# Local attention over eight cores: full-height head-pair matmuls, or 64-row matmuls of single heads

**Profiler page.** How to read it: one execution, slowest core, us unless ns; L and a number is a source line. 1 busy time by engine, 2 the same in 40 slices (tenths; PEclk the granted TensorE clock), 3 DMA queues, 4 the chain that set the end, 5 groups by cost and what they waited for, 6 DMA issues and landing times.

```text
span 460.2 us, 14767 instructions; the slowest of 8 cores (457.9 to 460.2 us)
## 1 busy us (share of the span) xinstructions
PE 429.6 (93%) x5275; PEld 357.2 (78%) x5275; DVE 411.5 (89%) x958; ACT 398.0 (87%) x746; POOL 314.6 (68%) x349
## 2 busy tenths in 40 slices
PE   3687789999999999999999999999999999999984
PEld 1354567878987888888888897888888888888863
DVE  2898899999998999999999999999999999999634
ACT  3764478999989999999999999999999999999961
POOL 2594777976586886497796488778579767665400
PEclk9999799999999999999999999999999999999999
DMA  4704331534331536033338125236306312311300
GB/s 102 253 0 145 82 88 48 138 94 163 64 96 43 137 94 204 26 94 85 103 84 227 36 61 163 61 101 175 82 21 172 86 34 60 95 39 45 95 4 23
DMA packets 22456, 42.84 MB, mean 93 GB/s; under 512 B 4976, under 2 KB 8176, under 8 KB 21744
## 3 DMA queue, kind: packets, MB, share of 16 engines
q1 hardware_dynamic: 22384, 41.90, 33.3%
HBM read 17.65 MB, written 0.26 MB: 39 GB/s over the span
## 4 chain that ended last, share of the span: by engine, by line
PE 78%; ACT 5%; issue 5%; POOL 4%; DVE 4%; DMA 2%; SPq 1%; POOLq 0%; ACTq 0%; DVEq 0%
PE b_sim L573 10%; PE b_pv L626 9%; PE b_proj L642 9%; PE b_proj L602 8%; PE b_c L602 5%; PE b_o L602 4%; PE b_o L589 3%; PE b_o L591 3%; PE b_o L590 3%; PE b_c L666 3%; PE b_o L675 3%; PE b_proj L589 2%; PE b_o L666 2%; PE b_proj L591 2%; PE b_proj L590 2%
## 5 line engine op out<-in xcount | busy, mean ns | idle before, releaser
L902 POOL TENSOR_TENSOR qn<-ropec,ropes 128x512 f32<-128x512 f32 x96 | 122.6, 1285 | 6.5 <-DVE ropes L1090 6.3
L907 POOL TENSOR_TENSOR qn<-qn,rinv 128x512 f32<-128x512 f32 x96 | 98.4, 1044 | 9.0 <-DVE rinv L968 8.8
L1096 DVE TENSOR_REDUCE ss<-sq 128x8 f32<-128x512 f32 x96 | 64.4, 676 | 0.4 <-ACT sq L764 0.2
L926 POOL TENSOR_TENSOR xs_lo<-XS,xs_hi 128x128 fp32r<-128x128 f32 x24 | 11.0, 460 | 64.2 <-ACT xs_hi L759 64.1
L852 POOL TENSOR_TENSOR wqkv_lo<-wqkv,wqkv_hi 128x512 fp32r<-128x512 f32 x36 | 46.5, 1295 | 10.1 <-ACT wqkv_hi L724 10.1
L573 PE MATMUL b_sim<-kpair,qT 128*32 128x128 f32 x1536 | 51.9, 275 | 1.0 <-issue 0.7
L626 PE MATMUL b_pv<-vpair,PT 128*32 128x130 f32 x1536 | 52.5, 276 | 0.2 <-ACT PT L803 0.2
L626 PEld LDWEIGHTS b_pv<-vpair,PT 128*32 128x32 f32 x1536 | 39.5, 108 | 12.2 <-issue 12.0
L642 PE MATMUL b_proj<-OT,wo 128*128 128x128 f32 x384 | 47.1, 276 | 0.1
L573 PEld LDWEIGHTS b_sim<-kpair,qT 128*32 128x32 f32 x1536 | 39.8, 109 | 9.3 <-issue 9.3
L642 PEld LDWEIGHTS b_proj<-OT,wo 128*128 128x128 f32 x384 | 44.8, 192 | 0.7 <-ACT OT L808 0.6
(11 more groups left out here) (182 smaller groups left out, 1223.3 us busy)
## 6 DMA issues: line engine op xcount, KB each, us to landing
vpair<-Vt SPq DMA_DIRECT2D x144, 130.0 KB, 2.5
wqkv<-Wqkv SPq DMA_DIRECT2D x5, 1536.0 KB, 7.5
vpair<-Vt SPq DMA_DIRECT2D x72, 65.0 KB, 2.1
wo<-Wo SPq DMA_DIRECT2D x6, 512.0 KB, 3.8
w<-W SPq DMA_DIRECT2D x6, 341.0 KB, 4.4
wqkv<-Wqkv SPq DMA_DIRECT2D x2, 768.0 KB, 8.2
w<-W SPq DMA_DIRECT2D x6, 192.0 KB, 5.2
Pr<-w_out SPq DMA_DIRECT2D x1, 512.0 KB, 9.9
```

The costliest lines, as they stand in the source:

```text
L902: pool.tensor_tensor(qn[:, c, :], ropec[:, n, :], ropes[:, n, :], ALU.add).then_inc(rope_added.sem, 1)
L907: pool.tensor_tensor(heads8(qn[:, c, :]), heads8(qn[:, c, :]), rinv[:, 8 * c:8 * c + 8].unsqueeze(2).broadcast_to([P, 8, DH]), ALU.mult).t ...
L1096: dve.tensor_reduce(ss[:, 8 * c:8 * c + 8], heads8(sq[:, c % 2, :]), AX.X, ALU.add).then_inc(summed.sem, 1)
```

**Old kernel.**

| what | value |
|---|---|
| time, median of 3 runs | 462.3 us (462.19 to 464.13) |
| span of the profiled execution, slowest core | 460.2 us (cores: 457.9 to 460.2) |
| mean granted TensorE clock | 0.990 to 0.996 of full speed |
| TensorE matmul busy | 429.6 us, 93%, 5275 records |
| TensorE weight load busy | 357.2 us, 78% |
| VectorE busy | 411.5 us, 89% |
| ScalarE busy | 398.0 us, 87% |
| GpSimd busy | 314.6 us, 68% |
| chain that ended last | TensorE 78%, ScalarE 5%, issue 5%, GpSimd 4%, VectorE 4% |

**Computes.**

```python
def attn_layer(x, Wqkv, qs, ksc, Wo):
    q, k, v = jnp.split(x @ Wqkv, 3, -1)            # 16 heads of 64
    q, k = l2norm(q) * qs, l2norm(k) * ksc
    q = q * cos * scale + rotate_half(q) * sin * scale
    k = k * cos / scale + rotate_half(k) * sin / scale
    # windows of 32 queries, the keys and values of this window and the one before
    sim = jnp.einsum('bhwie,bhwje->bhwij', bq, bk2) * 8.0
    sim = jnp.where(mask, -jnp.finfo(sim.dtype).max, sim)
    out = jnp.einsum('bhwij,bhwje->bhwie', softmax(sim), bv2)
    return out @ Wo                                  # after joining the heads

def ffn_layer(x, g, bln, W1, b1, W2, b2):
    a, gate = jnp.split((layernorm(x) * g + bln) @ W1 + b1, 2, -1)   # width 2 x 341
    return a * gelu(gate) @ W2 + b2

for i in range(6):
    x = attn_layer(shift_tokens(x), ...) + x
    x = ffn_layer(shift_tokens(x), ...) + x
```

**Change tried.**

- Scores and value products become matmuls of 64 contraction rows, one head each; the head in rows 0 to 63 and the head in rows 64 to 127 take turns in the instruction order, and each half writes a PSUM bank of its own. `kpair` and `vpair` become `kT` (one buffer per sequence) and `vwin`, without the zero blocks. The scores of a unit are one step instead of two.
- The exponential is taken as ScalarE moves the transpose from PSUM to SBUF, so TensorE transposes the shifted scores; the copy `ptc` is gone.
- Keys leave PSUM in one 128-partition copy instead of two of 64.
- `qn`, `Pr`, `PT`, `On`, `xn` and `hm` get two buffers each. The scores have two banks, the filled banks are four.
- The normalisation step `lnt` goes from VectorE to ScalarE.
- The order tables are new, and written for pairs of units, a and b; `Wo` is laid out for the new order of heads.

```diff
-FIRST_SLOTS = 4
+FIRST_PAIR, MIDDLE = 3, range(4, 8)
 ONLY_AT = {"wh": (2, 3), "wl": (2, 3), "rots": (3,)}
 
 
 def program(engine):
 
-    words = [(word, FIRST_SLOTS - 1) for word in FIRST[engine].split()]
-    words += [(word, slot) for slot in range(FIRST_SLOTS, UNITS - 1) for word in ORDER[engine].split()]
-    words += [(word, UNITS - 1) for word in LAST[engine].split()]
+    words = [(word, pair) for pair in MIDDLE for word in ORDER[engine].split()]
+    words = [(word, FIRST_PAIR) for word in FIRST[engine].split()] + words
+    words += [(word, UNITS // 2 - 1) for word in LAST[engine].split()]
     steps = []
-    for word, first in words:
+    for word, pair in words:
         kind, part = word.rstrip("'").split(".")
-        unit = first - word.count("'")
-        if unit >= 0 and (kind not in ONLY_AT or unit % TILES in ONLY_AT[kind] and unit // TILES < DEPTH - 1):
-            steps.append((kind, int(part), unit))
+        unit = 2 * (pair - word.count("'")) + "ab".index(part[1])
+        if 0 <= unit < UNITS and (kind not in ONLY_AT or unit % TILES in ONLY_AT[kind] and unit // TILES < DEPTH - 1):
+            steps.append((kind, int(part[0]), unit))
     assert len(steps) == len(set(steps))
...
-        kpair = sb("kpair", [P, PAIRS, 2, WIN + T])
-        Vt = [sb(f"Vt{i}", [P, 2, PAIRS, DH + 1]) for i in range(2)]
-        vpair = [sb(f"vpair{i}", [P, NW, 2, PAIRS, DH + 1]) for i in range(2)]
+        kT = [sb(f"kT{b}", [P, PAIRS, WIN + T]) for b in range(NB)]
+        Vt = [sb(f"Vt{i}", [P, 4, 4, DH + 1]) for i in range(2)]
+        vwin = [sb(f"vwin{i}", [P, NW, 2, 4, DH + 1]) for i in range(2)]
         mx = sb("mx", [P, 2, 8])
-        Pr = sb("Pr", [P, 2, 512])
-        PT = sb("PT", [P, 2, 512])
+        Pr = [sb(f"Pr{i}", [P, 2, 512]) for i in range(2)]
+        PT = [sb(f"PT{i}", [P, 2, 512]) for i in range(2)]
         rs = sb("rs", [P, 2, 4])
-        On = sb("On", [P, 2, 512])
+        On = [sb(f"On{i}", [P, 2, 512]) for i in range(2)]
         OT = [sb(f"OT{i}", [P, PAIRS, P]) for i in range(2)]
...
-        b_sim = ps("b_sim", [P, 512])
+        b_sim = [ps(f"b_sim{i}", [P, 512]) for i in range(2)]
         b_o = [ps(f"b_o{i}", [P, 512]) for i in range(2)]
-        b_c = ps("b_c", [P, 512])
...
+        def need_all(eng, signal, steps):
+
+            numbers = [signal.at(part, unit) for part, unit in steps if unit >= 0]
+            if numbers:
+                eng.wait_ge(signal.sem, max(numbers))
...
-            def mask_and_scores(unit, hh):
-                _, _, t = place(unit)
-                need(pe, masked, hh, unit)
-                need(pe, tr_copied, 2 + hh, unit)
-                need(pe, tr_copied, hh, unit)
-                for j in range(4):
+            for s in range(2):
+                if b_sim[s] in LA_OUT:
+                    pe.wait_ge(la_added, LA_OUT.index(b_sim[s]) + 1)
+                pe.matmul(b_sim[s][:], ident[:], zero[:].broadcast_to([P, 512]), start=True, stop=False, skip_group_check=True).then_inc(sim_opened, 1)
+
+            def mask_and_scores(unit, _):
+                _, b, t = place(unit)
+                need_all(pe, masked, [(0, unit), (1, unit)])
+                need_all(pe, tr_copied, [(c, unit) for c in range(4)])
+                for m in range(PAIRS):
                     for w in range(NW):
-                        m, k0 = 4 * hh + j, (NW * t + w) * WIN
-                        mm = pe.matmul(b_sim[w * WIN:(w + 1) * WIN, j * P:(j + 1) * P], qT[unit % 2][:, m, w * WIN:(w + 1) * WIN],
-                                       kpair[:, m, :, k0:k0 + KEYS], start=False, stop=j == 3 and w == NW - 1, skip_group_check=True)
+                        k0 = (NW * t + w) * WIN
+                        for r in range(2):
+                            rows = slice(r * DH, (r + 1) * DH)
+                            mm = pe.matmul(b_sim[r][w * WIN:(w + 1) * WIN, m * KEYS:(m + 1) * KEYS], qT[unit % 2][rows, m, w * WIN:(w + 1) * WIN],
+                                           kT[b][rows, m, k0:k0 + KEYS], start=False, stop=m == PAIRS - 1 and w == NW - 1, skip_group_check=True)
                 mm.then_inc(sim_full.sem, 1)
...
             def pt(unit, hh):
-                need(pe, p_ready, hh, unit)
-                transposed(("pt", hh, unit), Pr[:, hh, :], pt_full)
+                need(pe, sim_shifted, hh, unit)
+                transposed(("pt", hh, unit), Pr[unit % 2][:, hh, :], pt_full)
 
             def ot(unit, hh):
                 need(pe, on_done, hh, unit)
-                transposed(("ot", hh, unit), On[:, hh, :], ot_full)
+                transposed(("ot", hh, unit), On[unit % 2][:, hh, :], ot_full)
 
             def pv(unit, hh):
                 emptied(pe, BEFORE["pv", hh, unit])
                 if unit == 0:
                     pe.wait_ge(xs_filled, len(GROUPS))
                 need_v_placed(pe, unit)
-                need(pe, pt_copied, hh, unit)
-                for j in range(4):
+                need(pe, p_ready, hh, unit)
+                for i in range(4):
                     for w in range(NW):
-                        cols = slice((j % 2) * 2 * (DH + 1), (j % 2 + 1) * 2 * (DH + 1))
-                        mm = pe.matmul(b_pv[:, j // 2, :][w * WIN:(w + 1) * WIN, cols],
-                                       PT[:, hh, j * P + w * WIN:j * P + (w + 1) * WIN],
-                                       vpair[unit % 2][:, w, :, 4 * hh + j, :], start=True, stop=True, skip_group_check=True)
+                        q0 = i * P + w * WIN
+                        for r in range(2):
+                            rows = slice(r * KEYS, (r + 1) * KEYS)
+                            mm = pe.matmul(b_pv[:, r, :][w * WIN:(w + 1) * WIN, i * (DH + 1):(i + 1) * (DH + 1)],
+                                           PT[unit % 2][rows, hh, q0:q0 + WIN], vwin[unit % 2][rows, w, hh, i, :], start=True, stop=True,
+                                           skip_group_check=True)
                 mm.then_inc(o_full.sem, 1)
...
             def tr_copy(unit, c):
                 kind, hh = c // 2, c % 2
-                _, _, t = place(unit)
+                _, b, t = place(unit)
                 need(act, tr_full, c, unit)
                 src = bank("tr", c, unit)[:].rearrange("p (j q) -> p j q", j=4)
                 if kind == 0:
-                    need(act, sim_full, hh, unit - 2)
-                    act.activation(qT[unit % 2][:, 4 * hh:4 * hh + 4, :], src, ACT.Copy).then_inc(tr_copied.sem, 1)
+                    need(act, sim_full, 0, unit - 2)
+                    dst = qT[unit % 2][:, 4 * hh:4 * hh + 4, :]
                 else:
-                    need(act, sim_full, hh, unit - (1 if t == 0 else 2))
-                    dst = kpair[:, 4 * hh:4 * hh + 4, :, WIN + t * P:WIN + (t + 1) * P]
-                    act.activation(dst[0:DH, :, 0, :], src[0:DH], ACT.Copy)
-                    act.activation(dst[DH:P, :, 1, :], src[DH:P], ACT.Copy).then_inc(tr_copied.sem, 1)
+                    need_all(act, sim_full, [(0, unit - TILES), (0, unit - TILES + 1 - t)])
+                    dst = kT[b][:, 4 * hh:4 * hh + 4, WIN + t * P:WIN + (t + 1) * P]
+                act.activation(dst, src, ACT.Copy).then_inc(tr_copied.sem, 1)
 
             def place_mask(unit, hh):
                 _, _, t = place(unit)
-                if unit == 0 and hh == 0:
-                    act.wait_ge(sim_opened, 1)
-                emptied(act, BEFORE["qk", hh, unit])
-                act.activation(heads8(b_sim[:]), mask_f[:, t, :].unsqueeze(1).broadcast_to([P, 8, KEYS]), ACT.Copy).then_inc(masked.sem, 1)
+                if unit == 0:
+                    act.wait_ge(sim_opened, hh + 1)
+                need(act, sim_shifted, hh, unit - 1)
+                act.activation(heads8(b_sim[hh][:]), mask_f[:, t, :].unsqueeze(1).broadcast_to([P, 8, KEYS]), ACT.Copy).then_inc(masked.sem, 1)
 
             def exp(unit, hh):
-                need(act, sim_shifted, hh, unit)
-                act.activation(Pr[:, hh, :], Pr[:, hh, :], ACT.Exp, scale=QK_SCALE).then_inc(p_ready.sem, 1)
-
-            def pt_copy(unit, hh):
                 need(act, pt_full, hh, unit)
-                need(act, o_full, hh, unit - 1)
-                act.activation(PT[:, hh, :], bank("pt", hh, unit)[:], ACT.Copy).then_inc(pt_copied.sem, 1)
+                need(act, o_full, hh, unit - 2)
+                act.activation(PT[unit % 2][:, hh, :], bank("pt", hh, unit)[:], ACT.Exp, scale=QK_SCALE).then_inc(p_ready.sem, 1)
...
+            def normalised(unit, _):
+                need(act, var_r_done, 0, unit)
+                need(act, ln_full, 0, unit - 1)
+                act.activation(lnt[:], bank("mean", 0, unit)[:, 0:P], ACT.Identity, bias=zero[:], scale=var_r[:]).then_inc(lnt_done.sem, 1)
...
-            def softmax(unit, hh):
-                need(dve, sim_full, hh, unit)
-                need(dve, sim_shifted, 1 - hh, unit if hh else unit - 1)
-                s3 = heads8(b_sim[:])
```

(123 more changed lines are left out.)

278 lines of the change are left out of this document (192 added, 86 removed), and 8 rows, old and new, of the table BANK.

**After the run.** Slower: a run takes 2.2% more time than it did.

The changed kernel took 473.0 us (median of 4 runs, 471.7 to 480.0) against 462.6 us; the ratio is 1.0215, 95% interval 1.0182 to 1.0248. It is slower, by 1.8 to 2.5%, where 447 us were forecast.

A forecast was written before the change was run, and what follows sets the result against it. TensorE was taken to bound the steady part at 16.72 us per unit; after the change VectorE would set about 16.0, saving 0.7 us over some 22 units, 15 us, giving 447 us, range 436 to 464.

The forecast's parts named there:

- TensorE bounds the kernel before: Steady part, old kernel: TensorE takes 16.72 us per unit, busy 69.95 of 70.00 us; VectorE and ScalarE stand close behind.
- Tiles of different row halves overlap, and the attention steps shrink by 1.1 to 2.0 us a unit: Scores and value products: 128 records take 1.0 to 1.5 us instead of 2.04; TensorE falls to 14.7 to 15.6 us.
- the 6 ns per instruction: Start of a scores step: eight weight loads and four matmuls in flight after 0.07 us, so loads and matmuls overlap.
- 60 to 95 ns for 16 instructions: Scores and value products: eight records need 16 instructions, 60 to 95 ns, against 2 x 53 ns of streaming.
- VectorE then sets some 16.0 us a unit, and the kernel gains 15 us: Steady units: VectorE's 15.7 us plus idle time sets about 16.0, 0.7 us less over some 22 units.
- It might end slower, at 486 us, if a load and its matmul can't be issued closer than 20 ns: Scores and value products: 128 records then take 2.6 us, 1.1 us more per unit; chance of slower 0.12.
- The ends stay much as they are: Outside the steady units, start and end of the kernel: little change expected, no size given.

**Why the prediction was wrong.**

The main cause: 64-row matmuls of 64 columns double the instructions of the attention steps, and TensorE then runs out of instructions. It loses 20 to 28 us on each core at the borders of blocks of 256 instructions, and some of those stops are followed by 3.4 us at half clock. With the same columns through the same 64-row tiles in half as many matmuls (which computes other numbers) the kernel took 438.9 us instead of 473.0; with the kernel before cut into as many instructions as the changed one it took 484.3 us instead of 463.5.

- **TensorE bounds the kernel before.** Right. With the 64-row part alone undone, and all that lightens ScalarE and VectorE kept, the kernel took 467.0 us, 1.0043 times the kernel before.
- **Tiles of different row halves overlap, and the attention steps shrink by 1.1 to 2.0 us a unit.** Right, at the lower end: 4.1 us became 3.0. The pace is 11 to 12 ns for a weight load and its matmul, close to the 6 ns per instruction that was read from the first 0.07 us of a step. The sum set 60 to 95 ns for 16 instructions beside 2 x 53 ns of streaming: the 60 ns came from no row, and 106 ns would have made 1.7 us of a score step, which took 1.41, or 88 ns for 16 instructions. This is a limit of instructions and not of columns: half as many records of twice the width took 1.09 us for the scores where the narrow ones took 1.41.
- **VectorE then sets some 16.0 us a unit, and the kernel gains 15 us.** This step failed, for it took the steps back to back, and put nothing in the sum for the supply of instructions: 20 to 28 us of stops a core, and half clock behind some of them. In a stretch of the changed kernel two units took 36.3 us (value products at 202.0 and 238.3 us), 18.2 us each, with a stop in each. With half as many matmuls, where the supply suffices, units followed each other at 15.8 us (score steps at 209.95 and 273.11 us, four units apart), with VectorE busy 67.2 of 70 us, and the time was 438.9 us: the 16.0 us were even a little cautious.
- **It might end slower, at 486 us, if a load and its matmul can't be issued closer than 20 ns.** Wrong as a mechanism, though instructions were the right place to look. A pair issues every 11 to 12 ns while there are any. A rate that was measured over 0.07 us says nothing of a supply that must hold over 256 instructions.
- **The ends stay much as they are.** Nearly right. Behind the last value product the changed kernel ran 17.7 us where the old one had run 15.8 (medians of the eight cores). The first score step came 2.8 us later and the first value product 2.1 us earlier. No run parts what the ends cost.

What of the 34 us between 473.0 and 438.9 is stops, half clock and the faster pace of wide matmuls was not parted by a run. By the trace, stops and half of the time at half clock come to 24 to 35 us a core, and the spans less both lie at 436 to 439 us, with half as many matmuls at 430 to 434. So the supply takes most of the 34 us, and the pace some 5 (an estimate).

**What to carry to other kernels.**

Before cutting matmuls into smaller tiles, count the instructions of the densest stretch and compare it with what the trace shows of the instruction queue: here 256 instructions (128 records, each with a weight load) had to last some 3 us, and more with a late fetch. A gap that the profile calls "issue", inside a run of identical matmuls and at the same remainder of 256, is that supply. Half as many matmuls of twice the width removed it with the tables unchanged, but here they computed other numbers; how to get there with this attention's own products is open. Spreading the dense step in four pieces among TensorE's next steps nearly removed the stops too (0 to 3.0 us a core), but the kernel took 494.7 us against 473.0, with TensorE busy 16 us more and VectorE waiting 40 us more for scores.

**What the runs showed of the hardware.**

- In the changed kernel the next 256 instructions were fetched only once TensorE had entered the block ahead of them, in all cases but at most one of 65 on each core; in the kernel before 2 to 6 of some 42 packets a core were sent up to 0.5 us earlier than that. On the slowest core the packet of 16 KB took 0.9 to 1.7 us, and TensorE went on 1.4 to 1.6 us after it landed where it was waiting.
- Four of twelve stops on the slowest core, of 2.2 to 3.3 us, were followed by 3.4 us at a granted clock of 0.50; others, of 1.95 and 2.55 us, were not.
- A weight load and a matmul of 64 columns in 64-row, 32-column tiles issue every 11 to 12 ns. In 128-row tiles 64 records of half width took 1.11 to 1.15 us, 17 to 18 ns each, against 32 ns for records of full width.
- Halving the number of matmuls, at equal columns through the same 64-row tiles, was worth 34 us out of 473.
